# Late routing pieces set further apart, early chunks normalised on VectorE, weights sent by chunk, another set-up order

## The diff under test

- Late pieces (half steps of the expert stage): each piece on TensorE stands two to four half steps behind the piece that feeds it, where it stood one to three; the transpose of the late weights (`CWT_BY`) moves from 28 and 30 to 35 and 37, and `finish` and `backT` of the chunk before move one expert later.
- The second norm of chunks 0 and 1 is applied by VectorE at positions 8 and 9 of the last but one body, not by GpSimd; the pieces that follow move by two positions, and the low half of chunk 1 moves to the last body.
- The gate of chunks 0 and 1 computes one tile at each of positions 0 to 7 of the last body, where it did four tiles at each of positions 0 and 1. The top 2 follows later, and the early weights' copies stand behind the body.
- The routing weights of each chunk have their own semaphore, and SyncE writes out all of them, chunks 2 and 3 one by one; ScalarE wrote both in one transfer.
- Set-up: batch 1's projections use two banks by turns, and not the banks of the transposed scores. The wait for batch 1's last stage moves from the first score product of batch 0 to its first attend. The square root of batches 2 and up moves from position 13, behind the Exp table, to position 12.

```diff
--- before.py
+++ after.py
@@ -61,23 +61,24 @@
     CT_AT, CHI_AT, CLO_AT = 13, 13, 13
     QK1_AT, HI1_AT, STACK1_AT = (7, 9, 11, 13), (7, 10, 11, 13), (8, 10, 12, 14)
     XNT1_AT, H1_AT, HL1_AT = 0, 2, 5
-    VAR1_AT, STD_AT, RSTD_AT = 10, 13, 14
+    VAR1_AT, STD_AT, RSTD_AT = 10, 12, 14
     MODR_AT, MODR_OUT_AT, MOD1_AT, GUARD_AT = 4, 5, 6, 6
     EXP_TABLE_AT = 13
     MHI0_AT, MHI1_AT = 9, 0
 
-    VARA_AT, SHIFTA_AT, SEEDA_AT = 0, 1, 2
-    X2T_AT, H2_AT, H2L_AT = (8, 11), ((9, 10), (12, 13)), (11, 14)
-    GATE_AT, LOG_AT, GEXP_AT = (0, 1), 2, 3
-    SCORE_AT, TOP_AT, WEIGHT_AT, VARB_AT = 4, (5, 8), 9, 12
-    CWT_AT, CWT_OUT_AT = 12, (13, 14)
-
-    OT_BY, DIV_BY, CT_BY, CHI_BY, CLO_BY = 2, 2, 4, 4, 4
-    OUT_BY, RES_BY, ST2_BY, VARC_BY, SEEDC_BY, NEWTON_BY, XN2_BY = 6, 7, (3, 8), 9, 10, (5, 6, 7), 15
-    X2T_BY, H2_BY, H2L_BY = (9, 16), ((9, 10), (16, 17)), (11, 18)
-    GATE_BY, LOG_BY, GEXP_BY = (13, 20), (14, 20), 21
-    SCORE_BY, TOP_BY, WEIGHT_BY = 22, (23, 25), 26
-    CWT_BY, CWT_OUT_BY = (28, 30), (28, 30)
+    VARA_AT, SHIFTA_AT, SEEDA_AT, XN2_AT = 0, 1, 2, (8, 9)
+    X2T_AT, H2_AT, H2L_AT = (10, 13), ((11, 12), (14, 15)), 13
+    H2LATE_AT, VARB_AT, GATE_AT, LOG_AT, GEXP_AT = 0, 2, range(0, 8), 8, 9
+    SCORE_AT, TOP_AT, WEIGHT_AT = 9, (10, 11), 12
+    CWT_AT, CWT_OUT_AT = 15, 15
+
+    OT_BY, DIV_BY, CT_BY, CHI_BY, CLO_BY = 2, 2, 5, 5, 5
+    OUT_BY, RES_BY, ST2_BY, VARC_BY, SEEDC_BY, NEWTON_BY, XN2_BY = 8, 8, (3, 9), 10, 11, (6, 6, 7), 17
+    X2T_BY, H2_BY, H2L_BY = (11, 19), ((11, 12), (19, 20)), (13, 21)
+    GATE_BY, LOG_BY, GEXP_BY = (16, 24), (16, 24), 25
+    SCORE_BY, TOP_BY, WEIGHT_BY = 26, (28, 30), 32
+    CWT_BY, CWT_OUT_BY = (35, 37), (35, 37)
+    BACK_AT, FINISH_AT = 4, 5
     OUT_AT, RES_AT, ST2_AT = 15, 15, 1
     DMA = 16
 
@@ -200,8 +201,7 @@
         small_in = sem("small_in")
         w2_in = sem("w2_in")
         dram_out = sem("dram_out")
-        cw_early_out = [sem(f"cw_early_out{n}") for n in range(2)]
-        cw_late_out = sem("cw_late_out")
+        cw_out = [sem(f"cw_out{n}") for n in range(4)]
 
         idle_zero = sem("idle_zero")
         wsplit = sem("wsplit")
@@ -328,7 +328,7 @@
         def a_bank(b, n):
 
             if isinstance(b, int) and b < 2:
-                return bank[((A_BANK, PV_BANK, O_BANK, T_BANK), (A_BANK, PV_BANK, ST_BANK, ST_BANK + 1))[b][n]]
+                return bank[((A_BANK, PV_BANK, O_BANK, T_BANK), (A_BANK, PV_BANK, A_BANK, PV_BANK))[b][n]]
             return bank[A_BANK]
 
         def o_bank(b, qt):
@@ -398,19 +398,16 @@
             bodies(sp, body)
 
 
-            for c in range(EARLY):
+            def weights_out(c):
                 sp.wait_ge(cwT_done, c + 1)
-                sp.dma_start(cwd[:, c * CW:(c + 1) * CW], cwT[:, c * CW:(c + 1) * CW]).then_inc(cw_early_out[c], DMA)
+                sp.dma_start(cwd[:, c * CW:(c + 1) * CW], cwT[:, c * CW:(c + 1) * CW]).then_inc(cw_out[c], DMA)
 
             def store(c):
                 sp.wait_ge(yo_ready, c + 1)
                 sp.dma_start(y_d[:, c * CT:(c + 1) * CT, :], yo).then_inc(dram_out, DMA)
 
             def chunk(c):
-                if c < EARLY:
-                    sp.wait_ge(cw_early_out[c], DMA)
-                else:
-                    sp.wait_ge(cw_late_out, DMA)
+                sp.wait_ge(cw_out[c], DMA)
                 for n in range(1, NX):
                     r = n % R
 
@@ -418,11 +415,17 @@
                         sp.wait_ge(x_ready, x_before(c, n))
                     sp.dma_start(cwB[:, r, :], cwd[n - 1, c * CW:(c + 1) * CW].partition_broadcast(P))\
                      .then_inc(cwB_in[r], DMA)
+                    if n == 4 and c + 2 == NC:
+                        weights_out(c + 1)
                 if c > 0:
                     store(c - 1)
 
+            for c in range(EARLY):
+                weights_out(c)
             for c in range(NC):
                 chunk(c)
+                if c + 1 == EARLY:
+                    weights_out(EARLY)
             store(NC - 1)
             sp.wait_ge(dram_out, NC * DMA)
 
@@ -484,10 +487,7 @@
                 pool.tensor_scalar(shift1[:, T], shift1[:, T], -1.0, 0.0, ALU.mult, ALU.add).then_inc(shift2_done, 1)
 
             def normalise2(c):
-                if c == 0:
-                    pool.wait_ge(stage_ready, 4 * NB)
-                if c == 2:
-                    pool.wait_ge(x2T_done, 1)
+                pool.wait_ge(x2T_done, c - 1)
                 for k in range(CT):
                     t = c * CT + k
                     last = pool.tensor_scalar(xn2[c % 2][:, k * P:(k + 1) * P], xs[:, t, :], mv2[:, t, 0:1],
@@ -500,8 +500,6 @@
                 if at(b, NB - 2):
                     for n in range(3):
                         newton(0, n)
-                    normalise2(0)
-                    normalise2(1)
                 if at(b, -2) or at(b, -1):
                     for g in range(G):
                         masked(b + 2, g, POOL_HEADS[g] if at(b, -2) else range(J))
@@ -542,10 +540,11 @@
                 for n in range(NX):
                     if n > 0 or c > 0:
                         gate(c, n - 1) if n > 0 else gate(c - 1, NX - 1)
-                    if c == 0 and n in NEWTON_BY:
-                        newton(2, NEWTON_BY.index(n))
-                        if n == NEWTON_BY[-1]:
-                            shift2(2)
+                    for k in range(3):
+                        if c == 0 and n == NEWTON_BY[k]:
+                            newton(2, k)
+                    if c == 0 and n == NEWTON_BY[-1]:
+                        shift2(2)
                     expert(c, n)
 
 
@@ -692,8 +691,6 @@
                             h2_parts(c, H2_AT[c].index(i))
                     if last and i == GEXP_AT:
                         gate_exp(0)
-                    if last and i in CWT_OUT_AT:
-                        cwT_out(CWT_OUT_AT.index(i))
                     if i == FOURTH_OUT_AT and has(b, -1):
                         attended(b - 1, 1 - par, G - 1)
                     if i == (H1_AT if early(b) else H_AT) and has(b, 2):
@@ -725,6 +722,8 @@
                         act.activation(std1[:, FIRST:NT], std1[:, FIRST:NT], ACT.Sqrt).then_inc(std_done, 1)
 
             bodies(act, body)
+            for c in range(EARLY):
+                cwT_out(c)
             attended(NB - 1, (NB - 1) % 2, G - 1)
             act.wait_ge(w13lo, NX)
             act.wait_ge(small_in, 6 * DMA)
@@ -764,9 +763,6 @@
                     gate_exp(1)
                 if half_step in CWT_OUT_BY:
                     cwT_out(EARLY + CWT_OUT_BY.index(half_step))
-                if half_step == CWT_OUT_BY[-1]:
-                    act.wait_ge(cwT_done, NC)
-                    act.dma_start(cwd[:, EARLY * CW:NC * CW], cwT[:, EARLY * CW:NC * CW]).then_inc(cw_late_out, DMA)
 
             def sigmoid(c, n):
                 k = NX * c + n
@@ -962,6 +958,15 @@
                 dve.tensor_scalar(rstd2[:, T].bitcast(mybir.dt.int32), std1[:, T].bitcast(mybir.dt.int32), -1.0, 1597463007.0,
                                   ALU.mult, ALU.add).then_inc(seed2_done, 1)
 
+            def normalise2(c):
+                if c == 0:
+                    dve.wait_ge(newton2, 12)
+                for k in range(CT):
+                    t = c * CT + k
+                    last = dve.tensor_scalar(xn2[c % 2][:, k * P:(k + 1) * P], xs[:, t, :], mv2[:, t, 0:1],
+                                             rstd2[:, t:t + 1], ALU.subtract, ALU.mult)
+                last.then_inc(xn2_ready, 1)
+
             def h2_lo(c):
                 dve.wait_ge(h2_ready, 2 * c + 2)
                 dve.tensor_tensor(H2l[c], hf2[c % 2], H2h[c].bitcast(fp32), ALU.subtract).then_inc(h2l_ready, 1)
@@ -982,7 +987,7 @@
 
             def logits_less_max(part, chunks):
                 T = slice(chunks[0] * CT, (chunks[-1] + 1) * CT)
-                dve.wait_ge(gate_mm, chunks[-1] + 1)
+                dve.wait_ge(gate_mm, T.stop)
                 logits = bank[GATE_BANK[part]][:, T.start * NE:T.stop * NE].rearrange("p (t n) -> p t n", n=NE)
                 link(dve.tensor_reduce(out=r1[0][:, T], in_=logits, axis=AX.X, op=ALU.max))
                 dve.tensor_tensor(lg[:, T], logits, per_token(r1[0], T), ALU.subtract).then_inc(lg_ready, 1)
@@ -1059,8 +1064,12 @@
                         halved2(0)
                     if at(b, NB - 2) and i == SEEDA_AT:
                         seed2(0)
-                    if at(b, NB - 2) and i in H2L_AT:
-                        h2_lo(H2L_AT.index(i))
+                    if at(b, NB - 2) and i in XN2_AT:
+                        normalise2(XN2_AT.index(i))
+                    if at(b, NB - 2) and i == H2L_AT:
+                        h2_lo(0)
+                    if last and i == H2LATE_AT:
+                        h2_lo(1)
                     if last and i == LOG_AT:
                         logits_less_max(0, range(EARLY))
                     if last and i == SCORE_AT:
```

(30 more changed lines are left out.)

## The computation

```python
def _L0_attn_ref(x, w_q, w_k, w_v, w_o):            # x: (8, 256, 128), 16 heads of 8
    q = x @ w_q.T; k = x @ w_k.T; v = x @ w_v.T
    ...
    scores = jnp.einsum('bqhd,bkhd->bhqk', q, k) * scale
    weights = jax.nn.softmax(scores, axis=-1)
    out = jnp.einsum('bhqk,bkhd->bqhd', weights, v)
    return out.reshape(B, S, D_MODEL) @ w_o.T

def _L0_ffn_ref(x, gate_w, gate_b, w1, b1, ...):     # 8 experts, top 2, and a shared one
    scores = jax.nn.softmax(xt @ gate_w.T, axis=-1)
    idx = jax.lax.top_k(scores + gate_b, TOP_K)[1]
    weights = jnp.take_along_axis(scores, idx, axis=-1)
    cw = jnp.sum(jax.nn.one_hot(idx, E) * weights[..., None], axis=1)
    h1 = jnp.einsum('td,efd->etf', xt, w1) + b1[:, None, :]
    h3 = jnp.einsum('td,efd->etf', xt, w3) + b3[:, None, :]
    a = swiglu(h1 * h3)     # g = min(h[::2], 7), l = clip(h[1::2], -7, 7): g * sigmoid(1.702 g) * (l + 1)
    y = jnp.einsum('etf,edf->etd', a, w2) + b2[:, None, :]
    routed = jnp.einsum('te,etd->td', cw, y)
    sh = swiglu((xt @ sw1.T + sb1) * (xt @ sw3.T + sb3))
    return (routed + sh @ sw2.T + sb2).reshape(inp_shape)

mod = (_silu(L0_c) @ L0_wmod).reshape(8, 6, 1, -1)   # sa, ca, ga, sb, cb, gb
...
h = _layernorm(x) * (1 + ca) + sa
x = x + ga * _L0_attn_ref(h, ...)
h = _layernorm(x) * (1 + cb) + sb
x = x + gb * _L0_ffn_ref(h, ...)
```

## The kernel as it stood

| | before |
|---|---|
| median of 3 runs | 370.64 us (370.27 to 372.94) |
| profiled execution | 372.54 us, span 370.5 us |
| TensorE (PE) busy | 322.0 us, 87% |
| VectorE (DVE) busy | 286.5 us, 77% |
| ScalarE (ACT) busy | 223.0 us, 60% |
| GpSimd (POOL) busy | 197.4 us, 53% |
| granted TensorE clock, mean | 0.942 |

### Its profile

The page is one execution under the profiler, slowest core; times in us unless marked ns, Lnnn a source line. Parts: engine busy times, 40 slices in busy tenths (PEclk is TensorE's granted clock), DMA queues, the critical chain, the costliest instruction groups (busy, mean ns, idle before and its releaser), DMA issues.

```text
span 370.5 us, 6427 instructions
## 1 busy us (share of the span) xinstructions
PE 322.0 (87%) x1932; PEld 234.4 (63%) x1932; DVE 286.5 (77%) x571; ACT 223.0 (60%) x417; POOL 197.4 (53%) x289
## 2 busy tenths in 40 slices
PE   1694998999999999969899997699749999999973
PEld 1563775777786777756657675476437767776741
DVE  6786687888888888865454998568967989998982
ACT  4626878787968787747655562558325555464441
POOL 2254557474627272789114557445254567666670
PEclk9959899999999999998989998899969999999995
DMA  6810000200000000000003011010111221121110
GB/s 183 290 42 2 4 4 3 60 2 5 4 1 5 1 2 1 2 2 4 4 0 91 29 57 59 27 57 28 50 37 60 82 62 57 57 85 59 70 43 28
DMA packets 9419, 15.39 MB, mean 42 GB/s; under 512 B 3088, under 2 KB 3608, under 8 KB 9264
## 3 DMA queue, kind: packets, MB, share of 16 engines
q1 hardware_dynamic: 9232, 14.76, 12.4%
q10 hardware_dynamic: 160, 0.30, 0.4%
HBM read 13.67 MB, written 1.12 MB: 40 GB/s over the span
## 4 chain that ended last, share of the span: by engine, by line
PE 68%; DVE 12%; ACT 7%; issue 6%; POOL 4%; DMA 1%; POOLq 0%; DVEq 0%; ACTq 0%
PE bank L1169 11%; PE bank L1171 11%; PE bank L1170 11%; PE bank L1262 8%; PE bank L1234 7%; PE bank L1442 7%; PE bank L1248 6%; DVE M L877 2%; PE bank L1294 2%; PE bank L1279 1%; DVE F L1141 1%; DVE F L1088 1%; DMA xs<-in_x 1%; POOL Kx L460 1%; ACT F L617 1%
## 5 line engine op out<-in xcount | busy, mean ns | idle before, releaser
L877 DVE TENSOR_REDUCE M<-bank 128x2 f32<-128x512 f32 x128 | 85.8, 683 | 21.3 <-PE bank L1234 20.8
L617 ACT ACTIVATE F<-bank 128x512 f32<-128x512 f32 x128 | 73.6, 599 | 16.5 <-PE bank L1248 15.2
L539 POOL TENSOR_TENSOR F<-F 128x512 f32<-128x512 f32 x35 | 45.5, 1300 | 68.1 <-DVE F L1141 61.9
L1234 PE MATMUL bank<-Kx,Qst 128*128 128x512 f32 x128 | 61.1, 481 | 7.6 <-DVE M L877 6.4
L742 ACT ACTIVATE F<-bank,b 128x512 f32<-128x512 f32 x36 | 24.8, 688 | 56.1 <-PE bank L1171 56.1
L1248 PE MATMUL bank<-Qst,Kx 128*128 128x256 f32 x256 | 52.8, 292 | 4.4 <-DVE stage L860 3.4
L1248 PEld LDWEIGHTS bank<-Qst,Kx 128*128 128x128 f32 x256 | 48.2, 196 | 12.0 <-issue 4.8
L530 POOL TENSOR_TENSOR F<-F,cwB 128x512 f32<-128x512 f32 x32 | 45.7, 1428 | 0.2
L460 POOL TENSOR_SCALAR Kx<-stage,cols 128x256 fp32r<-128x256 f32 x96 | 45.0, 486 | 0.0
L457 POOL TENSOR_TENSOR Qst<-stage,zcol 128x256 fp32r<-128x256 f32 x24 | 14.7, 611 | 54.1 <-DVE stage L860 42.0
L1442 PE MATMUL bank<-F,w 128*128 128x512 f32 x72 | 38.8, 621 | 4.8 <-POOL F L539 3.0
(11 more groups left out here) (164 smaller groups left out, 673.2 us busy)
## 6 DMA issues: line engine op xcount, KB each, us to landing
cwB<-cw_scratch SPq DMA_DIRECT2D x32, 256.0 KB, 3.2
F<-in_w SPq DMA_DIRECT2D x1, 2304.0 KB, 11.4
Qst<-mhl SPq DMA_DIRECT2D x64, 4.0 KB
out_y<-ga_b SPq DMA_DIRECT2D x4, 256.0 KB, 3.4
xs<-in_x SPq DMA_DIRECT2D x3, 256.0 KB, 5.0
w<-in_w SPq DMA_DIRECT2D x1, 576.0 KB, 12.3
ga_b<-ga_scratch SPq DMA_DIRECT2D x1, 512.0 KB, 4.9
xs<-in_x ACTq DMA_DIRECT2D x1, 256.0 KB, 4.0
```

The lines of the kernel that those rows point to most:

```text
L539: pool.tensor_tensor(av[r], X[r], sg[r], ALU.mult).then_inc(a_ready, 1)
L617: act.activation(pt[i % PE_RING], bank[ST_BANK + i % 2][:], ACT.Exp, scale=SCALE)\
L877: dve.tensor_reduce(out=M[:, par, i % 2, 2 * (i // 2):2 * (i // 2) + 2], in_=bank[S_BANK + i % 2][:].rearrange("p (a k) -> p a k", a=2), a ...
L1234: pe.matmul(bank[S_BANK + i % 2][:], Qst[par][:, g, qt * P:(qt + 1) * P], Kx[:, par, 2 * pair:2 * pair + 2, :].rearrange("p a b -> p (a b) ...
```

## On the chip

New time over old: 0.9657, so faster.

| | before | after |
|---|---|---|
| median | 370.69 us (370.27 to 372.94, 4 runs) | 358.74 us (358.15 to 358.99, 4 runs) |
| ratio | 1 | 0.9657, 95% interval 0.9622 to 0.9693 |
| profiled execution | 372.54 us, span 370.5 us | 358.15 us, span 356.3 us |
| granted TensorE clock, mean | 0.942 | 0.969 |

What follows compares the result with a forecast made beforehand. The prediction took TensorE to set the pace where the change acts, with VectorE close behind. It summed 9 + 2 + 2 = 13 us off 370.6, so 357.6 us, range 352.5 to 365.5.

Steps and rivals of the forecast that it cites:

- three stops of TensorE: Expert stage with late routing: stops of 1.9, 3.3 and 5.7 us, 10.9 us together, mostly removed by moving producers ahead.
- the slow matmuls behind them: Expert stage: some nine, six and six first-layer matmuls at the lower clock after the stops, estimated at 4 us.
- the serial operations of the late routing: Expert stage: VectorE keeps them on top of 31.7 us of expert work a chunk, becoming the limit in places; 9 of 15 us counted.
- The step that failed: Last two attention bodies: the same four normalising operations are short on VectorE, so the 2.2 us wait for GpSimd nearly goes.
- The attention end: Last two attention bodies: GpSimd wait nearly gone, steadier clock from gate tiles, minus a later early-weights transpose; 2 us counted.
- The set-up: TensorE waits 3.4 us for batch 1's last stage behind two table loads; freed score products and earlier square root give 2 us.
- The way in which it might have ended slower: Chunk 2's late-transposed weights reach GpSimd late while VectorE's bunched routing stalls first layers: about 375 us; slower by over 1% 0.03.

## Afterwards

### Why the prediction was right in size, and where a step of it failed

**The main cause of the measured outcome: three stops of TensorE in chunks 0 and 1, which the wider spacing of the late pieces took away.** The forecast said that the waits of 1.9, 3.3 and 5.7 us, and the slow matmuls behind them, would mostly go when the pieces that feed TensorE stand further ahead, and counted 9 us. With the old positions put back into the changed kernel, the three stops were back (5.6, 4.1 and 1.9 us) and it took 367.27 us against 358.74: the spacing is worth 8.5 of the 12.0 us. By the traces 7.4 us of that stand in the two chunks, the rest ahead of them, where this edit touches nothing. Less came back than the stops were long: over the two chunks TensorE's idle time fell by 5.4 us, as smaller waits took the place of the three, and its busy time by 1.7 us, against the 4 us estimated for the slow matmuls. The granted clock over chunk 0 was 0.93 before and 1.00 after, over chunk 1 0.92 and 0.96.

**What the stops gave was partly taken back by VectorE, as forecast, but by another mechanism than the one named.** The forecast put it down to the serial operations of the late routing. Chunk 1 lost its 5.7 us stop and got only 1.1 us shorter (44.50 to 43.36), with VectorE busy for 41.39 of them. The operations as such are short: 0.22 us each in the last attention body. Beside GpSimd's two-input products the same operations took 1.0 to 1.3 us, ending just behind a product of GpSimd. With the eleven late ones that read two SBUF tensors made into ones that read one, their number unchanged (and the routing weights of chunks 2 and 3 then wrong), chunk 1 took 38.61 us and the kernel 353.55. So it is the sharing with GpSimd that costs chunk 1 4.75 us, not their number. The new positions made it worse: seven of the eleven took the long time, where four did before, which is 2.8 of the 3.6 us by which VectorE got busier in chunk 1. The Trainium skill, page "SBUF — State Buffer", section "SBUF: two separate sides", says that GpSimd and a VectorE operation with two SBUF inputs, or in a two-port mode, take a shared pair of ports as an exclusive lock for a whole instruction, and the other blocks. The trace agrees: 0.22 us against 1.2 for the same line.

**The step that failed: that four normalising operations are short on VectorE.** The forecast took the 2.2 us wait for GpSimd's normalisation (3.13 us for four operations) as nearly gone with the move. On VectorE four took 2.82 us, for GpSimd was splitting weights at that time, and VectorE's maxima stood behind them: TensorE waited 2.8 us in one piece. With the splits held back the four took 1.11 us and the kernel 354.31; with the normalisation given back to GpSimd, at 6.22 us for eight and again ahead of the splits, the kernel took 355.01, 3.7 us less than with VectorE beside the splits. The part of the change that was to take the wait away cost 3.7 us, and the later transposes took it away. The attention end as a whole is left with about 1.4 us of gain (12.0 less 8.5 and the 2.1 of the set-up; 2.2 us by the two traces, from the first attend to the first bias product, 163.7 to 161.5 us). That is near the 2 us forecast, by luck, and it is not well resolved: with the attention code unchanged and only the late pieces or the late routing altered, this stretch took 163.2 and 160.9 us. What the gate by tile, the later weights and the weights sent by chunk do in it was not tried alone.

**The set-up: forecast 2 us, from score products that no longer wait for batch 1's last stage and a square root ahead of the Exp table.** Only the second did it. With that one constant in the kernel before, three table loads of 1.28 us became one, TensorE's wait fell from 3.4 to 0.6 us and the first attend came 4.3 us earlier; in the full change it comes another 0.6 us earlier, which lies ahead of that wait and was not tried alone. The forecast had read two loads and missed the third, which stood before the first exponential. By the medians the constant is worth 2.1 us (370.96 to 368.91), by the ratio 1.6 to 4.0 us, so 2 us was the right order and what the trace shows at that point is twice that. The Trainium skill, page "ScalarE: Activation LUTs", section "What ACT_TABLE_LOAD costs", gives about 1283 ns for a load, and the trace has 1.28 us; it adds a drain of about 1.4 us for every switch, and in this trace the load began 0.01 us behind the activation ahead of it and the next activation 0.02 us behind the load, so here 1.28 us is the price that the measurement gives.

**The way in which it might have ended slower did not come.** Chunk 2, which uses the weights that are now transposed latest, took 34.32 us, the same as before. Of the other half of that fear, first layers stalled by VectorE's routing, 2.8 us of waits for VectorE's expert work came, in two pieces.

### What to carry to other kernels

Setting a producer further ahead of its consumer in program order gives back a stop and the clock lost behind it, until the next engine is full: here VectorE, at 41.4 of 43.4 us. Before moving small work to VectorE, look at what GpSimd runs at that time: here operations with two SBUF inputs took 1.0 to 1.3 us instead of 0.22, and one-input `tensor_scalar` ones 0.7 us instead of 0.28, so price such an operation from a row where both engines are busy. After such a move, time the kernel with the operation put back, and with the two kinds of work set apart; here each was about 4 us faster.

### What was not expected of the hardware

- A 128x64 `tensor_tensor` on VectorE took 0.22 us alone and 1.0 to 1.3 us beside GpSimd's 1.3 us products; a `tensor_reduce` of the same size took 0.22 us in both cases.
- Four 128x128 `tensor_scalar` took 1.11 us with GpSimd idle and 2.82 us beside its weight splits.
- The kernel with only the square root moved ranged from 366.83 to 370.47 us over eight runs, the fully changed one from 358.15 to 358.99 over four; it kept the three stops, and in its trace chunk 0 took 1.5 us more than in the kernel before with nearly the same stops, at a granted clock of 0.89 against 0.93. Why the clock differed is left open.
